# Feed-forward stage of a graph layer: first gate and up products by column halves, another order on VectorE, last tile stored in halves

**Profiler page.** One profiled execution on the slowest core, in us unless ns is written; L12 is line 12 of the kernel. 1 busy time (PEld: TensorE's weight loads), 2 busy tenths in 40 slices (PEclk: granted clock), 3 DMA queues, 4 the chain that ended last, 5 costly groups with the idle time before them and its releaser, 6 DMA issues.

```text
span 1599.8 us, 19058 instructions
## 1 busy us (share of the span) xinstructions
PE 1545.8 (97%) x7138; PEld 1252.4 (78%) x7138; DVE 885.9 (55%) x1329; ACT 412.4 (26%) x597; POOL 806.3 (50%) x700
## 2 busy tenths in 40 slices
PE   7999999999999999999999999999999999998998
PEld 6987777777778678888888888888877778878886
DVE  5353223444442220004888877885577766779886
ACT  5411112222222112113222222322311123243321
POOL 5327776667563136557545545555555543333220
PEclk9999999999999999999999999999999999999999
DMA  6332233333323123228767777777989894450001
GB/s 223 109 102 75 77 95 90 109 97 108 91 87 115 66 80 100 83 78 289 261 223 262 242 250 259 271 263 229 323 316 310 297 321 171 173 169 16 40 40 50
DMA packets 120459, 262.48 MB, mean 164 GB/s; under 512 B 23451, under 2 KB 37010, under 8 KB 120360
## 3 DMA queue, kind: packets, MB, share of 16 engines
q1 hardware_dynamic: 48568, 109.34, 20.2%
q0 software_dynamic: 33056, 83.02, 17.3%
q10 hardware_dynamic: 38736, 68.83, 11.6%
HBM read 193.33 MB, written 80.06 MB: 171 GB/s over the span
## 4 chain that ended last, share of the span: by engine, by line
PE 70%; DVE 16%; DMA 5%; issue 4%; POOL 2%; ACT 2%; ACTq 0%; SPq 0%; DVEq 0%; POOLq 0%
PE ps L1863 56%; PE ps L2104 4%; DMA source_rows<-relation_rows,row_list 3%; PE ps L2113 2%; DMA u_sum<-u_rows 2%; DVE u_sum L1604 2%; PE ps L1990 2%; PE ps L1946 1%; PE ps L1970 1%; PE ps L1982 1%; DVE source_rows_lo L1588 1%; ACT source_rows_hi L2340 1%; DVE wq_rows L589 1%; POOL xf L1037 1%; DVE xf L1753 1%
## 5 line engine op out<-in xcount | busy, mean ns | idle before, releaser
L1863 PE MATMUL ps<-WH,XTH 128*128 128x512 f32 (+1 forms) x1680 | 666.3, 397 | 0.5 <-DVE XTL L1099 0.5
L1863 PE MATMUL ps<-WH,XTL 128*128 128x512 f32 (+1 forms) x1680 | 651.9, 388 | 0.0
L1863 PE MATMUL ps<-WL,XTH 128*128 128x512 f32 (+1 forms) x1680 | 651.9, 388 | 0.0
L878 POOL TENSOR_TENSOR WL<-RAW,WH 128x512 fp32r<-128x512 f32 x176 | 234.5, 1334 | 271.3 <-ACT WH L2252 269.2
L1863 PEld LDWEIGHTS ps<-WH,XTH 128*128 128x128 f32 x1680 | 318.2, 189 | 66.8 <-issue 7.1
L1863 PEld LDWEIGHTS ps<-WH,XTL 128*128 128x128 f32 x1680 | 316.3, 188 | 64.5
L1863 PEld LDWEIGHTS ps<-WL,XTH 128*128 128x128 f32 x1680 | 317.1, 189 | 60.6 <-issue 2.4
L934 POOL DMA_INDIRECT source_rows<-relation_rows,row_list x180 | 217.9, 1211 | 244.0 <-DVE u_sum L1604 127.6
L2280 ACT ACTIVATE EV<-ps 128x512 f32<-128x512 f32 x180 | 107.5, 597 | 626.3 <-PE ps L1863 565.5
L955 POOL DMA_INDIRECT edge_lists<-edge_words x160 | 196.8, 1230 | 46.4 <-issue 44.4
L1604 DVE SCALAR_TENSOR_TENSOR u_sum<-source_rows,weight_list,u_sum 128x1024 f32<-128x1024 f32 x120 | 163.0, 1358 | 49.2 <-DMA source_rows<-relation_rows,row_list 39.1
(11 more groups left out here) (316 smaller groups left out, 1518.5 us busy)
## 6 DMA issues: line engine op xcount, KB each, us to landing
relation_rows<-EV ACTq DMA_DIRECT2D x160, 256.0 KB, 2.2
RAW<-in_L_gnn_weight SPq DMA_DIRECT2D x128, 256.0 KB, 2.9
u_rows<-u_sum SPq DMA_DIRECT2D x20, 512.0 KB, 5.5
RAW<-in_L_gnn_w_gate SPq DMA_DIRECT2D x32, 256.0 KB, 4.8
mix_rows<-mix_rows_out ACTq DMA_DIRECT2D x10, 512.0 KB, 2.6
root_rows<-EV ACTq DMA_DIRECT2D x20, 256.0 KB, 5.0
u_sum<-u_rows SPq DMA_DIRECT2D x10, 512.0 KB, 6.8
bias_rows<-root_rows SPq DMA_DIRECT2D x10, 512.0 KB, 6.1
```

What stands on the lines that cost most here:

```text
L878: g.tensor_tensor(WL[:, h % 2, k, 0:w], RAW[:, q % 4, 0:w], WH[:, h % 2, k, 0:w].bitcast(F32), ALU.subtract).then_inc(w_lo, 1)
L1863: mm = t_.matmul(ps[:, bank, 0:w], a[:, t, k, :], b[:, s, k, 0:w], start=(k == 0 and j == 0), stop=(k == KT - 1 and j == 2))
```

**Old kernel.**

| what | value |
|---|---|
| median of 3 runs | 1604.83 us (1604.75 to 1608.31) |
| profiled execution: its own time, its span | 1601.57 us, 1599.8 us |
| TensorE (PE) busy | 1545.8 us, 97% |
| VectorE (DVE) busy | 885.9 us, 55% |
| GpSimd (POOL) busy | 806.3 us, 50% |
| ScalarE (ACT) busy | 412.4 us, 26% |
| mean granted TensorE clock | 0.994 of full speed |
| first transposition of the stage (`xf` of tile 0) starts on TensorE | 1430.83 us |
| last residual sum ends on VectorE | 1596.4 us |

**Task.**

```python
xn = layernorm(x)                                   # 1250 rows x 1024
x = x + gnn(xn, edges) + mix(xn)                    # relational graph layer and attention
n = layernorm(x)
gate = q4(n) @ q4(w_gate).T                         # 1024 -> 352
up = q4(n) @ q4(w_up).T
h = silu(gate) * up
x = x + q4(h) @ q4(w_down).T                        # 352 -> 1024
# q4: blocks of 16 along a row, scaled by their largest magnitude / 6,
# rounded to the grid 0, .5, 1, 1.5, 2, 3, 4, 6, and scaled back
```

**Modification.** TensorE no longer transposes six weight blocks before the first product. After three (all of the gate columns) it starts on tile 0's gate half, one of the three partial products at a time, with the other weight blocks between them, and then does the up half in the same way. VectorE takes the gate sums of tile 8 and the rounding of tile 1 ahead of the weight splits. In the loop it takes `hidden`, `lo_xf`, `xf_round`, the residual sum, `xf_begin` and `lo_hidden` in this order. The three steps of tile 9's gate sum are put into the first three turns of the loop. ScalarE runs a one-column Silu before the first split. The last down product is done by column halves, with a residual sum and a store for each.

```diff
...
-def in_tiles(eng, body, steady):
-    with eng.Fori(0, steady) as i:
-        for s in range(2):
-            body(2 * i + s, s)
-    for t in range(2 * steady, NT):
-        body(t, t % 2)
 def wt_count(n):
...
 def wt_bank(n):
-    return (2, 4, 0)[n % 3] if n < 6 else (6, 6, 0, 6)[n - 6]
+    return (2, 4, 0, 4, 0, 4)[n] if n < 6 else (6, 6, 0, 6)[n - 6]
...
     def store(t, s):
         sp.wait_ge(y_ready, t + 1 + START)
-        n = LAST if isinstance(t, int) and t == NT - 1 else P
-        sp.dma_start(out[bass.ds(t * P, n), :], YO[0:n, s, :]).then_inc(y_out[s], 16)
-    in_tiles(sp, store, NT // 2 - 1)
-    for s in range(2):
-        sp.wait_ge(y_out[s], 16 * NT // 2 + START)
+        sp.dma_start(out[bass.ds(t * P, P), :], YO[:, s, :]).then_inc(y_out[s], 16)
+    def store_half(t, b):
+        half = slice(512 * b, 512 * b + 512)
+        sp.wait_ge(y_ready, t + 1 + b + START)
+        sp.dma_start(out[t * P:t * P + LAST, half], YO[0:LAST, t % 2, half]).then_inc(y_out[t % 2], 16)
+    with sp.Fori(0, NT // 2 - 1) as i:
+        for s in range(2):
+            store(2 * i + s, s)
+    store(NT - 2, 0)
+    for b in range(2):
+        store_half(NT - 1, b)
+    sp.wait_ge(y_out[0], 16 * (NT // 2) + START)
+    sp.wait_ge(y_out[1], 16 * (NT // 2 + 1) + START)
...
 def _(pool):
...
             scaled(t + 1)
-        if t == 2:
+        if t == 5:
             second_rstd(3, slice(NT - 2, NT))
...
-    def gate_products(t):
+    def gate_first(t):
...
+    def gate_second(t):
+        s = t % 2
         dve.wait_ge(prod_d, t + 1)
...
-    def gate_sums(t):
+    def gate_sum(t, part):
...
         ev_ = EV[:, s, :]
-        steps = 3 * t + (2 if t == NT - 2 else 1)
-        dve.wait_ge(dve_d, steps)
-        dve.wait_ge(gate_copied, t + 1)
-        ch = Chain(dve, dve_d, steps)
-        ch.step(v.scalar_tensor_tensor(ev_, ev_, shift[:, t:t + 1], ZD[:, s, :], ALU.add, ALU.mult))
-        dve.wait_ge(rest_ready, t + 1)
-        ch.step(v.tensor_tensor(U[:, t, :], MD[:, s, :], ev_, ALU.subtract))
-        for b in range(2):
-            st = v.bn_stats(stats2[:, 2 * t + b, :], U[:, t, 512 * b:512 * b + 512])
-        st.then_inc(x2_ready, 1)
-        dve.wait_ge(x2_ready, t + 1)
+        if part == 0:
+            dve.wait_ge(dve_d, 3 * t + 1)
+            dve.wait_ge(gate_copied, t + 1)
+            v.scalar_tensor_tensor(ev_, ev_, shift[:, t:t + 1], ZD[:, s, :], ALU.add,
+                                   ALU.mult).then_inc(dve_d, 1)
+        elif part == 1:
+            dve.wait_ge(dve_d, 3 * t + 2)
+            dve.wait_ge(rest_ready, t + 1)
+            v.tensor_tensor(U[:, t, :], MD[:, s, :], ev_, ALU.subtract).then_inc(dve_d, 1)
+        else:
+            dve.wait_ge(dve_d, 3 * t + 3)
+            for b in range(2):
+                st = v.bn_stats(stats2[:, 2 * t + b, :], U[:, t, 512 * b:512 * b + 512])
+            st.then_inc(x2_ready, 1)
+            dve.wait_ge(x2_ready, t + 1)
+    def gate_sums(t):
+        for part in range(3):
+            gate_sum(t, part)
     def second_stats(tiles):
...
+    def residual_half(t, b):
+        s, half = t % 2, slice(512 * b, 512 * b + 512)
+        dve.wait_ge(down_ps, t + 1 + b + START)
+        if b == 0:
+            dve.wait_ge(y_out[s], 8 * (t - s) + START)
+        v.tensor_tensor(YO[:, s, half], ps[:, 6 + b, :], U[:, t, half], ALU.add).then_inc(y_ready, 1)
     def lo_weights(tiles):
...
         lo_u(t + 1)
-        gate_products(t)
+        gate_first(t)
+        gate_second(t)
         gate_sums(t)
...
     xf_begin(1)
-    gate_products(NT - 2)
+    gate_first(NT - 2)
+    gate_second(NT - 2)
+    gate_sums(NT - 2)
+    xf_round(1)
+    gate_first(NT - 1)
+    gate_second(NT - 1)
     lo_xf(0)
-    lo_weights(range(0, 6))
-    xf_round(1)
-    gate_products(NT - 1)
+    lo_weights([0, 1, 2])
     xf_begin(2)
-    gate_sums(NT - 2)
+    lo_weights([3, 4, 5])
+    lo_xf(1)
     lo_weights([6])
-    lo_xf(1)
+    xf_round(2)
+    lo_weights([7])
     hidden(0)
-    lo_weights([7, 8])
-    xf_round(2)
-    lo_weights([9])
+    lo_weights([8, 9])
+    xf_begin(3)
     lo_hidden(0)
-    xf_begin(3)
-    gate_sums(NT - 1)
-    second_stats(range(NT - 2, NT)).then_inc(mv2_ready, 1)
-    lo_xf(2)
     for t in range(2, NT):
+        hidden(t - 1)
+        lo_xf(t)
         if t + 1 < NT:
             xf_round(t + 1)
-        hidden(t - 1)
         residual(t - 2)
...
         lo_hidden(t - 1)
-        if t + 1 < NT:
-            lo_xf(t + 1)
+        if t < 5:
+            gate_sum(NT - 1, t - 2)
+        if t == 4:
+            second_stats(range(NT - 2, NT)).then_inc(mv2_ready, 1)
     hidden(NT - 1)
...
     lo_hidden(NT - 1)
-    residual(NT - 1)
+    for b in range(2):
+        residual_half(NT - 1, b)
...
 def _(pe):
...
+    def gate_up_first(b, n):
+        a, w = ((TH, WG_H), (TL, WG_H), (TH, WG_L))[n]
+        if n == 0:
+            pe.wait_ge(th_e, 1)
+            pe.wait_ge(wt_hi, wt_count(3 * (b + 1)))
+            pe.wait_ge(wt_lo, 1)
+        if n == 1:
+            pe.wait_ge(tl_e, 1)
+        if n == 2:
+            pe.wait_ge(wt_lo, 3 * (b + 1))
+        for k in range(KT):
+            mm = t_.matmul(ps[:, 2 + b, 0:I_FF], a[:, 0, k, :], w[:, k, I_FF * b:I_FF * (b + 1)],
+                           start=(k == 0 and n == 0), stop=(k == KT - 1 and n == 2))
+        return mm
     def transpose_h(t, s):
...
     def down(t, s):
-        pe.wait_ge(th2, 2 * t + 2)
+        pe.wait_ge(th2, 2 * t + 1)
         if t >= 1:
...
             for c, w in CHUNKS:
+                if n == 0 and c == 2:
+                    pe.wait_ge(th2, 2 * t + 2)
                 for b in range(2):
...
+    def down_last(t, s):
+        pe.wait_ge(y_ready, t + START)
+        for b in range(2):
+            for n, (a, wt) in enumerate(((T2H, WD_H), (T2H, WD_L), (T2L, WD_H))):
+                if n == 2:
+                    pe.wait_ge(tl2, t + 1 + START)
+                for c, w in CHUNKS:
+                    pe.wait_ge(th2, 2 * t + (2 if c == 2 else 1))
+                    mm = t_.matmul(ps[:, 6 + b, :], a[0:w, c, :], wt[0:w, c, 512 * b:512 * b + 512],
+                                   start=(c == 0 and n == 0), stop=(c == 2 and n == 2))
+            mm.then_inc(down_ps, 1)
     def body(t, s, ahead=True):
...
             if 3 <= n < 6:
-                pe.wait_ge(wt_lo, n - 2)
+                pe.wait_ge(wt_lo, n - 1)
             if n == 7:
...
     transpose_xf(0, 0)
-    transpose_weights(range(0, 6))
-    pe.wait_ge(wt_lo, 6)
-    gate_up(0, 0)
+    transpose_weights([0, 1, 2])
+    gate_up_first(0, 0)
+    transpose_weights([3])
+    gate_up_first(0, 1)
+    transpose_weights([4])
+    gate_up_first(0, 2)
+    transpose_weights([5])
+    pe.wait_ge(wt_lo, 5)
+    transpose_xf(1, 1)
+    gate_up_first(1, 0)
     pe.wait_ge(gate_copied, NT)
     transpose_weights([6])
-    transpose_xf(1, 1)
-    gate_up(1, 1, lambda n: transpose_weights([7 + n]))
-    transpose_weights([9])
+    gate_up_first(1, 1)
+    gate_up_first(1, 2).then_inc(gu_ps, 1)
+    transpose_weights([7])
+    gate_up(1, 1, lambda n: transpose_weights([8 + n]))
     transpose_h(0, 0)
+    pe.wait_ge(wt_lo, 9)
+    transpose_xf(2, 0)
     pe.wait_ge(wt_lo, len(NAT_TILES))
     down(0, 0)
-    transpose_xf(2, 0)
     for t in range(2, NT - 1):
...
     transpose_h(NT - 1, 1)
-    down(NT - 1, 1)
+    down_last(NT - 1, 1)
...
 def _(act):
...
     magic(1)
+    a.activation(rstd_1[:, 0:1], rstd_1[:, 0:1], ACT.Silu)
     hi_xf(0)
-    hi_weights(range(0, 6))
+    hi_weights([0, 1, 2])
     norm_xf(2)
+    hi_weights([3, 4, 5])
+    hi_xf(1)
     hi_weights([6])
-    hi_xf(1)
+    magic(2)
     silu(0)
-    magic(2)
-    hi_weights([7, 8])
+    hi_weights([7])
     norm_xf(3)
-    hi_weights([9])
+    hi_weights([8, 9])
     for t in range(1, NT):
```

**Effect.** Faster: a run takes 1.1% less time than it did.

The median fell from 1604.79 us (four runs) to 1587.8 us (1585.99 to 1589.3, four runs), 17.0 us less. The ratio is 0.9889, with a 95% interval of 0.9871 to 0.9906. The profiled execution took 1585.99 us.

What follows compares the result with a forecast made beforehand. VectorE was taken to set the feed-forward stage's pace, by its amount of work and then one wait per tile. Savings of 7.5 (approach) + 3 (loop) + 1 (last tile) = 11.5 us gave 1593.5 us, range 1588 to 1600.

Steps and rivals of the forecast that it cites:

- the approach: Feed-forward stage ahead of the loop: moving 10.4 us of VectorE work into its idle gap saves 7 to 8 us.
- the loop: Seven turns: 0.9 us saved in each, 6 us, less about 3 us for tile 9's gate sum, leaving 3 us.
- the end: Halved last tile: about half a residual sum and some of the store saved, 1 us.
- the 0.93 us of TensorE's idle time: Each loop turn: TensorE's wait for hidden rows gets covered, bringing a turn from 14.45 us near 13.5 us.
- the amount of its work: Approach: VectorE's work sets the pace first; with 10.4 us moved into the 9.25 us gap, TensorE becomes the limit.
- three pieces of tile 9's gate sum: First three loop turns: the sum, some 5.7 us, leaves the approach and costs the loop about 3 us.
- The rival that the prediction named: Loop: serial ring's handoffs make turns 15.5 us, seven lose 7 us, approach gains only 6; 1608 us, no separate chance given.

**Why the kernel became 17 us faster where 11.5 were predicted.**

The prediction put the time at 1593.5 us, in a range of 1588 to 1600. The direction and the places of the gain were right. The measured 1587.8 us lies just below the range, because two terms of the sum were too small (the approach 9.0 us for 7.5, the loop 6.8 for 3) and one had the wrong sign in the trace (the end, 0.3 us lost for 1 gained).

**Main cause.** The approach (from the first transposition of the stage to tile 2's gate and up product) and the loop behind it both lost waits between engines: of 15.5 us that the traces show (168.97 to 153.44 us for the stage), 9.0 come from the approach, 6.8 from the seven turns of the loop, and the end gives 0.3 back. The approach gained only because two moves were made together. With TensorE's early start on column halves but VectorE's rounding and gate sums left late, the approach took 42.67 us, and with VectorE's work moved forward but TensorE in its old order 44.33 us, against 42.57 before and 33.59 with both. In the loop VectorE's order made the gain: with the old order put back alone, seven turns took 100.81 us against 95.00.

**The step that failed most is the loop's.** The prediction took the 0.93 us of TensorE's idle time that the trace shows per turn as all that a turn could lose, and so 13.5 us as the least. An undisturbed turn came to 13.15 us, and the loop gave 6.8 us where 3 were in the sum. This is 3.8 of the 5.5 us by which the prediction fell short.

**The approach: near in size, wrong in its reason.** The prediction said that VectorE sets the pace by the amount of its work, that 10.4 us of it could go into an idle gap, and that TensorE would then limit the approach to a gain of 7 to 8 us. The gap was filled as said. But the amount of work was not the bound: moved forward alone it left VectorE idle for 10.39 us and gained nothing (ratio 1.0005). The bound was a chain that goes back and forth: TensorE waits for tile 1's rounded rows or the low parts of weights, VectorE waits for weight blocks that TensorE transposes only after a whole product. Either move cuts one direction. With both cut, TensorE goes through the approach without long gaps, and it also keeps its clock. The approach on TensorE (window, its length, then busy time of TensorE, weight loads, VectorE, ScalarE and GpSimd, granted clock, DMA share, GB/s), before and then after:

```profile
1430.83:1473.40 42.57, 34.92 (x214) 31.86 (x212) 39.33 (x51) 17.48 (x25) 8.73 (x4) 0.92 0.18 56
```

```profile
1430.76:1464.35 33.59, 30.78 (x215) 29.27 (x213) 29.37 (x49) 18.19 (x26) 8.73 (x4) 1.00 0.23 71
```

TensorE does the same matmuls in both. Its idle time fell by 4.8 us (7.65 to 2.81) and its busy time by 4.1 us. Most of the 4.1 is the clock. Before, TensorE waited 2.02 us ahead of the first product and 2.00 us ahead of the first down product, and both then ran slowly:

```profile
1440.89 4.04 PE L2153 MATMUL ps<-gate_up_hi,TH 128*128 128x352 f32 x16 [2.02 <-DVE gate_up_lo L1787]
1444.73 3.12 PE L2153 MATMUL ps<-gate_up_lo,TH 128*128 128x352 f32 x16
1447.69 2.75 PE L2153 MATMUL ps<-gate_up_hi,TL 128*128 128x352 f32 x16
...
1465.41 2.41 PE L2175 MATMUL ps<-down_hi,hidden_t_hi 128*128 128x512 f32 x6 [2.00 <-DVE down_lo L1787]
1467.63 2.40 PE L2175 MATMUL ps<-down_lo,hidden_t_hi 128*128 128x512 f32 x6
1469.86 1.55 PE L2175 MATMUL ps<-down_hi,hidden_t_lo 128*128 128x512 f32 x6
```

By starts these four groups took 3.84, 2.96, 2.22 and 2.23 us, where the same groups take 2.59, 2.59, 1.47 and 1.40 us at full clock, 3.2 us in all. After, no group of the approach was slowed. So about 3.2 of the 9.0 us are the clock, for which the sum had no term, and that 9.0 lies near the predicted 7.5 is in part luck. It is also a single trace on each side: with the last tile stored whole the nearly unchanged approach took 35.76 us, at a mean granted clock of 0.95, which would be a gain of 6.8. No run took out alone the one-column Silu (it moves a table load of 1.28 us on ScalarE from 1453.05 to 1424.55 us) or the transposition of tile 2 ahead of the first down product, so their shares are not shown.

**The loop: 6.8 us where 3 were in the sum.** An undisturbed turn became 1.30 us shorter, and with VectorE's old order put back alone it returned to 14.45 us and to the same 0.93 us of shown idle time. In the old order the hidden rows stand behind a rounding that waits 1.43 us for ScalarE's magnitude; in the new one they come first. That a turn lost more than 0.93 us can be read from starts. In a turn before, the transposition of the hidden rows began 3.68 us after the third product did (1508.14 to 1511.82 us), after the change 2.59 us (1538.22 to 1540.81): the wait cost 1.09 us, not 0.93, because the record of the matmuls ahead of it runs on into the wait. The other 0.2 us lay in the two steps behind it, the transposition of the next rows and the start of the down product. The Trainium skill, Perfetto Trace Analysis, section Tensor Engine Instruction (MATMUL, LD_WEIGHTS), says that "the TE profile time is a model, not a measurement"; the trace agrees, with 0.93 us shown and 1.09 us by starts. Seven turns at 1.30 us are 9.1 us. The first turn before had been 15.13 us, 0.7 longer than the others, which went too. The three pieces of tile 9's gate sum cost 1.18, 1.38 and 0.43 us, together 3.0, as the prediction had them: 9.1 + 0.7 - 3.0 = 6.8.

A collision that the prediction did not see enters here. In seven of the ten tiles before, one small operation of the hidden rows' quantization ran beside GpSimd's rescaling and took 1.03 or 1.04 us; after, it took 0.18 or 0.19 us in all ten. Before (two lines), then after:

```profile
1506.38 1.94 POOL L1044 TENSOR_TENSOR xf<-xf,edge_words 128x1024 f32<-128x1024 f32 x1 [3.75 <-DVE xf L1753]
1507.33 1.04 DVE L573 TENSOR_SCALAR hidden_scale<-hidden_scale 128x22 f32<-128x22 f32 x1
```

```profile
1544.73 0.18 DVE L565 TENSOR_SCALAR hidden_scale<-hidden_scale 128x22 f32<-128x22 f32 x1
```

The slow one ends when GpSimd does (1508.37 and 1508.32 us). The whole chain from silu's result to the quantized hidden rows, for which TensorE waited, took 5.54 us before (1506.22 to 1511.76 us) and 4.68 after (1530.48 to 1535.16). With the old order put back the operation took 1.03 or 1.04 us again in six tiles; no run separates its share of the 1.30 us from that of the order itself.

**The pieces of the gate sum.** In the loop the first two pieces took 2.52 us each on VectorE, where the same operations took 1.28 us (at 1410.43 us of the trace after) and 1.23 us (at 1471.06 us of the trace before) with GpSimd idle. After, the first piece on VectorE and the scaling beside it on GpSimd:

```profile
1473.86 2.52 DVE L1731 SCALAR_TENSOR_TENSOR EV<-EV,shift,z_tile 128x1024 f32<-128x1024 f32 x1
```

```profile
1473.37 1.94 POOL L1038 TENSOR_TENSOR xf<-xf,edge_words 128x1024 f32<-128x1024 f32 x1 [1.23 <-DVE edge_words L568]
```

The operation reads two tensors in SBUF, and this one ends about one usual duration after GpSimd's scaling does (1475.31 us). The Trainium skill, GPSIMD Engine Reference, section Specifications, lists the SBUF interfaces as shared with VectorE, with contention where VectorE reads two SBUF inputs; the trace agrees, 2.52 us against 1.28. With VectorE's old loop order put back, the same two pieces met the scaling for only its last 0.3 us: they took 1.40 us each, and their turns were no longer than others.

**The end: the saving was right, and something else took it.** The prediction gave the halved last tile 1 us. The halves are worth 1.2 to 1.3 us, by two pairs of traces with equal clocks (24.58 us whole and 23.37 halved, both at full clock; 26.14 and 24.85, both lowered). But in the traced execution of the changed kernel TensorE had just waited 0.95 and 0.71 us, and the first nine matmuls of the last product ran at a mean granted clock of 0.54, near the lower level of 1.2 GHz, and took 3.75 us instead of 2.19, a loss of 1.6 us. With VectorE's rounding and gate sums left late the program has the same instructions and the same two waits at its end, and there they ran at full clock. So which execution is hit is not set by the end of the program as such; what sets it stays open. The Trainium skill, TensorE: Matmul & The Clock Gate, section What's actually happening, calls the number of slow matmuls at the start of a kernel "run-variable"; here the two traces differ in the same way at the end of one, 3.75 and 2.19 us for the same nine matmuls.

**The rival that the prediction named, a loop slowed by one serial ring to 15.5 us a turn, did not happen.** Rounding and rescaling did come behind the hidden rows, but GpSimd's rows held TensorE up only in the turns with pieces of the gate sum, by 0.96, 1.19 and 0.22 us of shown idle time at the transposition of the next rows. Without pieces the ring closes inside TensorE's 13.15 us.

**What is not explained.** The sum of the parts is 15.5 us, and the medians differ by 17.0. The two traced executions differ by 15.6 us (1601.57 and 1585.99), as the parts do; they lie 3.2 and 1.8 us below their medians. So the other 1.4 us lie in executions that were not traced, and no row assigns them. Without them the time would have been about 1589 us, just inside the range.

**What to carry to other kernels.**

Where two engines feed each other back and forth, moving work on one of them can be worth nothing until the other's order is changed too; before summing a gain from idle time, ask what the freed engine would wait for next. Measure what a wait costs TensorE from start to start of its instructions, in a turn with the wait and one without, since the idle column can show less than the wait costs. Look also at the clock behind a wait: some 3.2 us of what the approach gained was time at the lower clock after waits of 2 us. Work that is put into a loop as filler should not read two SBUF tensors on VectorE beside a GpSimd operation on SBUF, where two such pieces took twice their time here.

**What the runs showed of the hardware that was not expected.**

With VectorE's rounding and gate sums moved forward alone, and TensorE in its old order, TensorE waited 2.06 and 2.71 us and then ran the next product's first sixteen matmuls in 4.86 us instead of 2.59; in that trace the approach became 1.8 us longer, though the times show no difference (ratio 1.0005). A VectorE operation on 128x22 numbers took 1.03 us beside GpSimd's rescaling and 0.18 us without it. And the same end of the program ran its last product at a mean granted clock of 0.54 in one traced execution and at full clock in another, 1.6 us apart, which is more than the halving of that product saves.
